# Transposes of the unit matrix in TensorE's gaps, at the start and the end of a four-layer graph attention kernel

## Chip, cores, metric

The kernel runs on one core of one Trainium2 chip. The metric is the device time of one execution in microseconds, start of the program to its end. The core's engines are TensorE (PE, matmuls; its weight loads are listed as PEld), VectorE (DVE), ScalarE (ACT), GpSimd (POOL) and SyncE (SP, which issues the DMAs). Each runs its own queue of instructions in order and waits for the others by semaphores.

## What is computed

Input are 128 graphs of 128 nodes with 512 features each, x (128, 128, 512) in float32, and their adjacency matrices. Four layers follow each other; each begins with a layer norm and a relu and adds its result to x. Cut to what matters:

```python
# per layer: h = relu(layernorm(x)); x = x + gat(h)
# layers 0 and 1 (weights W, vector a):
Wh = h @ W
e = leaky_relu(s_i[:, :, None] + s_j[:, None, :])     # s_i = Wh @ a1, s_j = Wh @ a2
e = where(adj, e, -big)
out = leaky_relu(softmax(e, axis=1) @ Wh)             # layer 0
out = elu(softmax(e, axis=2) @ Wh)                    # layer 1
# layer 2: scores from h @ W_fc.T, values are h itself: elu(attn @ h)
# layer 3: two attention steps; 4 heads of 256 features, elu, then 1 head of 512
xl = (h @ W1).reshape(B, N, 4, 256)                   # attention per head over the masked graph (with self loops)
h = elu(gat_layer(h, mask, W1, ...)); x = x + gat_layer(h, mask, W2, ...)
```

The program calls the last two parts 3 and 4, so there are five attention steps, 0 to 4, per graph.

## The kernel before

One graph fills the 128 partitions, and the graphs are worked as a pipeline. `in_turns` runs over turns t; in turn t the names g0, g1, g2, ... stand for the graphs t, t-1, t-2, ..., and each engine has a hand-ordered list of steps, `if g0:`, `if g1:`, ..., which it goes through once in every turn. TensorE's list works on attention step 0 of g0, step 1 of g1, step 2 of g2 and the turn of h3 for the next step, step 3 of g3, step 4 of g4. VectorE's, ScalarE's and GpSimd's lists are shifted by one where a step ends in the next turn: on VectorE, L1253 (the mask `m_le0` for g0) stands in the same turn as L1269 (`m_self` of g1, which reads the turned mask in bank `ps_mask`), and ahead of it. The eight PSUM banks are shared by many tiles: `ps_z4`, `ps_hT3` and `ps_z1` are one bank, `ps_z2`, `ps_y1` and `ps_rows3` another.

A matrix product in float32 is written as three products of rounded parts (`product`, L476 to L478: hi x hi, hi x lo, lo x hi; `mix`, L490 to L492, in the same manner). Transposes are `pe.transpose`, a matmul with `eye` as the other operand. Score rows are turned by L547 (step 2, `ps_z2`), L561 (step 1, `ps_z1`), L571 (step 0, `ps_z0`) and L625 (step 4, `ps_z4`); attention matrices by L575, L588, L618 and L674; the mask by L534; h3 by L660. L601 and L612 are the mixes of steps 1 and 0, eight passes each, L669 and L680 those of step 3, L497 the score rows of step 3, L703 its scores.

In the first turns the weights are also prepared: DMAs bring raw weights into tiles that are used later (x3, val3a, val3b, sc3, att3), ScalarE rounds them to w_hi, GpSimd subtracts to get w_lo (L983 for w3, L1086 and L1117 for w4), and VectorE reduces weights against score vectors (`score_vectors`, L1133, and `score_vectors_of_heads`, 32 reductions at L1144). `in_all_rows` (L471) spreads a column of such a vector over all rows.

Of the kernel before, what the change touches and what calls it, by code (L numbers as in the profile page):

```python
# [11 lines left out]
P = 128  # L12
# [53 lines left out]
def gat_layers_kernel(nc, x, adj, w0, a0, w1, a1, wfc, afc, w3, as3, ad3, b3, w4, as4, ad4, b4,  # L66
# [9 lines left out]
    with ExitStack() as ctx:  # L76
# [391 lines left out]
        def _(pe):  # L468
# [24 lines left out]

            def score_rows():
# [6 lines left out]
            def turn(g0, g1, g2, g3, g4, g5, g6, g7):  # L501
# [7 lines left out]
                if g0 and g0.first:  # L509
                    pe.wait_ge(consts_loaded, 48)  # L510
                    pe.wait_ge(v0_dots_done, 8)
                    in_all_rows(ps_v0a, v_f[0], 0).then_inc(pe_setup_done, 1)
# [11 lines left out]
                if g4:  # L524
                    pe.wait_ge(h4a_lo_done, g4.count())
                    product(ps_prod4, h4_hi_a, h4_lo_a, 0, w_hi[4], w_lo[4], 0, 0, C4)

                if g0:
                    pe.wait_ge(mask_le0_done, g0.count())
                    if g0.has_past(1):  # L530
                        pe.wait_ge(mask_self_done, g0.count(back=1))
                    if g0.has_past(4):
                        pe.wait_ge(h4b_lo_done, g0.count(back=4))
                    pe.transpose(ps_mask[:, 0:P], m_le0[:], eye[:]).then_inc(mask_turn_done, 1)  # L534
# [7 lines left out]
                if g4:  # L542
                    product(ps_prod4, h4_hi_a, h4_lo_a, 3, w_hi[4], w_lo[4], 3, 0, C4)

# [14 lines left out]
                if g1:  # L559
                    pe.wait_ge(dots1b_done, g1.count())  # L560
# [5 lines left out]
                if g4:  # L566
                    product(ps_prod4, h4_hi_b, h4_lo_b, 2, w_hi[4], w_lo[4], 6, 0, C4)

# [14 lines left out]
                if g3:  # L583
                    product(ps_prod3a, hT_hi3, hT_lo3, 3, w_hi[3], w_lo[3], 3, 0, C).then_inc(prod3a_3_done, 1)

# [35 lines left out]
                if g4:  # L621
                    pe.wait_ge(dots4b_done, g4.count())
                    if g4.has_next(3):
                        pe.wait_ge(mixT1_lo_done, g4.count(back=-3))
                    pe.transpose(ps_z4[:, 0:P], s4[:, g4.slot, 0:1].broadcast_to([P, P]), eye[:]).then_inc(z4_row_done, 1)  # L625
# [14 lines left out]
                if g0:  # L640
                    pe.wait_ge(mixT0_lo_done, g0.count())
                    if g0.has_past(3):
                        pe.wait_ge(att3_copy_done, g0.count(back=3))
                    product(ps_y0, mix_hi0, mix_lo0, 0, w_hi[0], w_lo[0], 0, 0, 4)
# [10 lines left out]
                if g2:  # L655
                    pe.wait_ge(norm3_done, g2.count())
                    if g2.has_past(2):
                        pe.wait_ge(max4_done, g2.count(back=2))
                    for c in range(C):
# [3 lines left out]
                if g3:  # L663
                    pe.wait_ge(val3b_bias_done, g3.count())
                    pe.wait_ge(att3_copy_done, g3.count())
                    if g3.has_next(3):
                        pe.wait_ge(mask_self_done, g3.count(back=-3))
# [765 lines left out]
```

## Time and profile before

| what | value |
|---|---|
| median of 3 runs | 3225.02 us (3224.83 to 3225.05) |
| profiled execution | 3222.88 us, span of the profile 3221.1 us |
| TensorE matmul busy (PE) | 3134.9 us, 97% of the span, 17312 instructions |
| weight loads (PEld) | 2626.2 us, 82% |
| VectorE / ScalarE / GpSimd busy | 2647.4 (82%) / 2526.8 (78%) / 1659.0 (52%) us |
| TensorE's share of the chain that ended last | 96% |
| PE, busy tenths in 40 slices | first slice 2, last 7, second 8, all others 9 |
| TensorE's granted clock in 40 slices | 8 tenths in the first two and the last, 9 or more in all others |

Busy time of a matmul includes its tail, during which the next one already runs; the start-to-start distance is what one costs in a stream. The granted clock is given as a share of 2.4 GHz: 1.00 is 2.4 GHz and 0.50 is 1.2 GHz. The profile names an idle time's releaser by the semaphore events. A slice is 80.5 us.

### The profile page before, as it was taken

The page shows a single profiled execution, that of the slowest core. Times are in us where ns is not written, and L with a number is a line of the kernel's source. Part 1 is how long each engine was busy: PE and PEld are TensorE (multiplying, and loading weights), DVE is VectorE, ACT ScalarE, POOL GpSimd, SP SyncE. Part 2 cuts the span into 40 slices and gives each one's busy share as a digit, 9 for nine tenths or more (in the row PEclk, how much of TensorE's full clock was granted, in tenths as well). Part 3 has the DMA queues.
Part 4 walks back from the last instruction along what each step waited for, and adds up shares of the span by engine and source line. Part 5 has one row for each costly group of instructions (what it writes and reads, how often), then busy time and mean ns, then how long its engine had stood idle before and what let it go on. Part 6 is the DMA issues. An engine that isn't in the chain of part 4 may idle for free.

```text
span 3221.1 us, 55704 instructions
## 1 busy us (share of the span) xinstructions
PE 3134.9 (97%) x17312; PEld 2626.2 (82%) x17312; DVE 2647.4 (82%) x8429; ACT 2526.8 (78%) x6552; POOL 1659.0 (52%) x2967
## 2 busy tenths in 40 slices
PE   2899999999999999999999999999999999999997
PEld 2688888888888888888888888888888888888886
DVE  7688888888888888888888888888888888888885
ACT  3778878887887887887887887788788788788784
POOL 5455555555555555545545555555555555554552
PEclk8899999999999999999999999999999999999998
DMA  3000000000000000000000000000000000000000
GB/s 129 22 27 26 23 27 24 25 27 23 27 27 23 26 27 23 26 27 23 26 23 27 26 23 27 24 26 27 23 26 27 23 26 27 23 26 26 25 19 17
DMA packets 60071, 88.91 MB, mean 28 GB/s; under 512 B 6624, under 2 KB 23136, under 8 KB 59776
## 3 DMA queue, kind: packets, MB, share of 16 engines
q1 hardware_dynamic: 59776, 85.35, 8.4%
q8 instruction: 139, 2.28, 0.3%
q14 instruction: 156, 1.28, 0.1%
HBM read 51.77 MB, written 33.55 MB: 26 GB/s over the span
## 4 chain that ended last, share of the span: by engine, by line
PE 96%; DVE 2%; ACT 1%; POOL 0%; DMA 0%; issue 0%; SPq 0%; DVEq 0%; ACTq 0%
PE ps_bank L476 22%; PE ps_bank L478 22%; PE ps_bank L477 22%; PE ps_bank L601 4%; PE ps_bank L669 4%; PE ps_bank L680 4%; PE ps_bank L612 4%; PE ps_bank L497 2%; PE ps_bank L490 2%; PE ps_bank L491 2%; PE ps_bank L492 2%; PE ps_bank L660 2%; PE ps_bank L618 2%; PE ps_bank L703 1%; DVE sb_h L1144 1%; DVE sb_h L1133 1%
## 5 line engine op out<-in xcount | busy, mean ns | idle before, releaser
L1078 POOL TENSOR_TENSOR sb_val_lo<-sb_h,sb_val_hi 128x512 fp32r<-128x512 f32 x128 | 165.1, 1290 | 669.5 <-DVE sb_s L1378 661.5
L476 PE MATMUL ps_bank<-sb_w_hi,sb_hT_hi 128*128 128x512 f32 x1024 | 422.2, 412 | 0.0
L476 PE MATMUL ps_bank<-sb_w_hi,sb_mix_hi 128*128 128x512 f32 x1024 | 415.7, 406 | 1.9 <-DVE sb_mix_lo L1213 1.6
L478 PE MATMUL ps_bank<-sb_w_hi,sb_hT_lo 128*128 128x512 f32 x1024 | 404.7, 395 | 0.0
L478 PE MATMUL ps_bank<-sb_w_hi,sb_mix_lo 128*128 128x512 f32 x1024 | 404.6, 395 | 0.0
L477 PE MATMUL ps_bank<-sb_w_lo,sb_hT_hi 128*128 128x512 f32 x1024 | 404.0, 395 | 0.0
L477 PE MATMUL ps_bank<-sb_w_lo,sb_mix_hi 128*128 128x512 f32 x1024 | 403.8, 394 | 0.0
L1094 POOL TENSOR_TENSOR sb_h<-sb_x,sb_h 128x512 f32<-128x512 f32 x128 | 163.9, 1281 | 274.7 <-ACT sb_h L853 274.7
L897 ACT ACTIVATE sb_h<-ps_bank 128x512 f32<-128x512 f32 x128 | 76.6, 598 | 247.6 <-PE ps_bank L478 247.6
L476 PE MATMUL ps_bank<-sb_w_hi,sb_h_hi_b 128*128 128x512 f32 x512 | 234.4, 458 | 0.0
L478 PEld LDWEIGHTS ps_bank<-sb_w_hi,sb_mix_lo 128*128 128x128 f32 x1024 | 191.9, 187 | 47.1
L478 PEld LDWEIGHTS ps_bank<-sb_w_hi,sb_hT_lo 128*128 128x128 f32 x1024 | 192.3, 188 | 46.3
L476 PEld LDWEIGHTS ps_bank<-sb_w_hi,sb_mix_hi 128*128 128x128 f32 x1024 | 192.3, 188 | 42.9 <-DVE sb_mix_lo L1213 1.8
L477 PEld LDWEIGHTS ps_bank<-sb_w_lo,sb_mix_hi 128*128 128x128 f32 x1024 | 192.5, 188 | 40.9
L477 PEld LDWEIGHTS ps_bank<-sb_w_lo,sb_hT_hi 128*128 128x128 f32 x1024 | 193.3, 189 | 34.0
L1277 DVE SCALAR_TENSOR_TENSOR sb_x<-ps_bank,sb_h 128x512 f32<-128x512 f32 x128 | 88.5, 692 | 159.1 <-POOL sb_h L1006 159.1
L476 PEld LDWEIGHTS ps_bank<-sb_w_hi,sb_hT_hi 128*128 128x128 f32 x1024 | 193.6, 189 | 28.3
L476 PE MATMUL ps_bank<-sb_w_hi,sb_h_hi_a 128*128 128x512 f32 x512 | 213.5, 417 | 2.3 <-DVE sb_h_lo_a L1338 2.3
L477 PE MATMUL ps_bank<-sb_w_lo,sb_h_hi_a 128*128 128x512 f32 x512 | 202.9, 396 | 0.0
L478 PE MATMUL ps_bank<-sb_w_hi,sb_h_lo_a 128*128 128x512 f32 x512 | 202.6, 396 | 0.0
L478 PE MATMUL ps_bank<-sb_w_hi,sb_h_lo_b 128*128 128x512 f32 x512 | 202.1, 395 | 0.0
L477 PE MATMUL ps_bank<-sb_w_lo,sb_h_hi_b 128*128 128x512 f32 x512 | 202.0, 395 | 0.0
(246 smaller groups left out, 10497.5 us busy)
## 6 DMA issues: line engine op xcount, KB each, us to landing
sb_x<-in_x SPq DMA_DIRECT2D x128, 256.0 KB, 2.7
out<-sb_x SPq DMA_DIRECT2D x128, 256.0 KB, 2.0
sb_adj_i<-in_adj SPq DMA_DIRECT2D x128, 64.0 KB, 2.1
sb_x<-in_w SPq DMA_DIRECT2D x3, 1024.0 KB, 5.7
sb_sc<-in_w SPq DMA_DIRECT2D x3, 256.0 KB, 6.3
sb_att<-in_w SPq DMA_DIRECT2D x3, 256.0 KB, 6.1
sb_val3a<-in_w SPq DMA_DIRECT2D x3, 256.0 KB, 5.9
sb_val3b<-in_w SPq DMA_DIRECT2D x3, 256.0 KB, 6.2
```

What stands on the lines that cost most here:

```text
L476: pe.matmul(dst[:], a, wh[:, k, q * F:(q + 1) * F], start=(k == 0), stop=False)
L477: pe.matmul(dst[:], a, wl[:, k, q * F:(q + 1) * F], start=False, stop=False)
L478: return pe.matmul(dst[:], b, wh[:, k, q * F:(q + 1) * F], start=False, stop=(k == n - 1))
L490: pe.matmul(dst[:], att_hi[:], val_hi[:], start=True, stop=False)
L601: mm = pe.matmul(ps_mixT1[:, c * P:(c + 1) * P], h1[:, c * P:(c + 1) * P], att1[:], start=True, stop=True)
L612: mm = pe.matmul(ps_mixT0[:, c * P:(c + 1) * P], h0[:, c * P:(c + 1) * P], sc0[:], start=True, stop=True)
L669: mm = pe.matmul(ps_mix3b[:, f * P:(f + 1) * P], val3b[:, f * P:(f + 1) * P], att3[:, 2 + f // 2, :], start=True, stop=True)
L680: mm = pe.matmul(ps_mix3a[:, f * P:(f + 1) * P], val3a[:, f * P:(f + 1) * P], att3[:, 0 + f // 2, :], start=True, stop=True)
L897: act.activation(h1[:], ps_y1[:], ACT.Relu, scale=-1.0).then_inc(neg1_done, 1)
L1078: pool.tensor_tensor(val_lo2[:], h2[:], val_hi2[:].bitcast(F32), ALU.subtract).then_inc(val2_lo_done, 1)
L1094: pool.tensor_tensor(h2[:], x2[:, g2.slot, :], h2[:], ALU.add).then_inc(resid2_done, 1)
L1277: dve.scalar_tensor_tensor(out=x2[:, g2.slot, :], in0=ps_y1[:], scalar=0.0, in1=h1[:], op0=ALU.max, op1=ALU.add).then_inc(x2_sum_done, 1)
```

## The change

A helper `keep_warm(dst, n)` issues n transposes of the unit matrix into the first 128 columns of a bank. At fourteen places of TensorE's list it is called ahead of a wait for data, each for a few graphs only; elsewhere n is 0 and nothing is issued. Where the bank must first be released by another engine, that wait is written ahead of the transposes: some are waits that stood behind the data's wait and move ahead of it, some are new (`x2_sum_done`, `max3_done`, `max1_done`). In one place (`ps_y4`) the transposes stand behind the wait for data. In all, 478 transposes are added. On ScalarE the activation of `v_b[2][:, 1]` now also counts `act_setup_done`, and the values that later steps wait for are one higher (those lines are left out below); two waits of one step are swapped.

```diff
@@ -491,6 +491,11 @@
                 pe.matmul(dst[:], att_hi[:], val_lo[:], start=False, stop=False)
                 return pe.matmul(dst[:], att_lo[:], val_hi[:], start=False, stop=True)
 
+            def keep_warm(dst, n):
+
+                for _ in range(n):
+                    pe.transpose(dst[:, 0:P], eye[:], eye[:])
+
             def score_rows():
                 for c in range(C):
                     for part in (hT_hi3, hT_lo3):
@@ -508,6 +513,9 @@
 
                 if g0 and g0.first:
                     pe.wait_ge(consts_loaded, 48)
+                    keep_warm(ps_v0a, 23)
+
+                if g0 and g0.first:
                     pe.wait_ge(v0_dots_done, 8)
                     in_all_rows(ps_v0a, v_f[0], 0).then_inc(pe_setup_done, 1)
 
@@ -522,15 +530,21 @@
                     in_all_rows(ps_v2a, v_f[2], 0).then_inc(pe_setup_done, 1)
 
                 if g4:
+                    keep_warm(ps_prod4, {127: 16}.get(g4.index, 0))
+
+                if g4:
                     pe.wait_ge(h4a_lo_done, g4.count())
                     product(ps_prod4, h4_hi_a, h4_lo_a, 0, w_hi[4], w_lo[4], 0, 0, C4)
 
                 if g0:
-                    pe.wait_ge(mask_le0_done, g0.count())
                     if g0.has_past(1):
                         pe.wait_ge(mask_self_done, g0.count(back=1))
                     if g0.has_past(4):
                         pe.wait_ge(h4b_lo_done, g0.count(back=4))
+                    keep_warm(ps_mask, {1: 119}.get(g0.index, 0))
+
+                if g0:
+                    pe.wait_ge(mask_le0_done, g0.count())
                     pe.transpose(ps_mask[:, 0:P], m_le0[:], eye[:]).then_inc(mask_turn_done, 1)
 
                 if g4:
@@ -541,6 +555,12 @@
 
                 if g4:
                     product(ps_prod4, h4_hi_a, h4_lo_a, 3, w_hi[4], w_lo[4], 3, 0, C4)
+
+                if g2:
+                    pe.wait_ge(x2_sum_done, g2.count())
+                    if g2.has_past(1):
+                        pe.wait_ge(max3_done, g2.count(back=1))
+                    keep_warm(ps_z2, {0: 65, 1: 16}.get(g2.index, 0))
 
                 if g2:
                     pe.wait_ge(dots2b_done, g2.count())
@@ -557,6 +577,11 @@
                     product(ps_prod3b, hT_hi3, hT_lo3, 2, w_hi[3], w_lo[3], 2, 1, C)
 
                 if g1:
+                    if g1.first:
+                        pe.wait_ge(act_setup_done, 11)
+                    keep_warm(ps_z1, {0: 28, 1: 6}.get(g1.index, 0))
+
+                if g1:
                     pe.wait_ge(dots1b_done, g1.count())
                     pe.transpose(ps_z1[:, 0:P], s1[:, g1.slot, 0:1].broadcast_to([P, P]), eye[:]).then_inc(z1_row_done, 1)
 
@@ -567,6 +592,9 @@
                     product(ps_prod4, h4_hi_b, h4_lo_b, 2, w_hi[4], w_lo[4], 6, 0, C4)
 
                 if g0:
+                    keep_warm(ps_z0, {0: 62, 1: 6, 2: 9, 3: 4}.get(g0.index, 0))
+
+                if g0:
                     pe.wait_ge(dots0b_done, g0.count())
                     pe.transpose(ps_z0[:, 0:P], s0[:, g0.slot, 0:1].broadcast_to([P, P]), eye[:]).then_inc(z0_row_done, 1)
 
@@ -582,6 +610,10 @@
 
                 if g3:
                     product(ps_prod3a, hT_hi3, hT_lo3, 3, w_hi[3], w_lo[3], 3, 0, C).then_inc(prod3a_3_done, 1)
+
+                if g1:
+                    pe.wait_ge(max1_done, g1.count())
+                    keep_warm(ps_att1, {0: 15, 1: 4}.get(g1.index, 0))
 
                 if g1:
                     pe.wait_ge(attn1_done, g1.count())
@@ -619,9 +651,12 @@
                     mm.then_inc(att3_turn_done, 1)
 
                 if g4:
-                    pe.wait_ge(dots4b_done, g4.count())
                     if g4.has_next(3):
                         pe.wait_ge(mixT1_lo_done, g4.count(back=-3))
+                    keep_warm(ps_z4, {127: 10}.get(g4.index, 0))
+
+                if g4:
+                    pe.wait_ge(dots4b_done, g4.count())
                     pe.transpose(ps_z4[:, 0:P], s4[:, g4.slot, 0:1].broadcast_to([P, P]), eye[:]).then_inc(z4_row_done, 1)
 
                 if g1:
@@ -638,9 +673,12 @@
                     product(ps_y1, mix_hi1, mix_lo1, 3, w_hi[1], w_lo[1], 3, 0, 4).then_inc(prod1_3_done, 1)
 
                 if g0:
-                    pe.wait_ge(mixT0_lo_done, g0.count())
                     if g0.has_past(3):
                         pe.wait_ge(att3_copy_done, g0.count(back=3))
+                    keep_warm(ps_y0, {0: 11}.get(g0.index, 0))
+
+                if g0:
+                    pe.wait_ge(mixT0_lo_done, g0.count())
                     product(ps_y0, mix_hi0, mix_lo0, 0, w_hi[0], w_lo[0], 0, 0, 4)
 
                 if g0:
@@ -653,21 +691,30 @@
                     product(ps_y0, mix_hi0, mix_lo0, 3, w_hi[0], w_lo[0], 3, 0, 4).then_inc(prod0_3_done, 1)
 
                 if g2:
-                    pe.wait_ge(norm3_done, g2.count())
                     if g2.has_past(2):
                         pe.wait_ge(max4_done, g2.count(back=2))
+                    keep_warm(ps_hT3, {126: 16, 127: 38}.get(g2.index, 0))
+
+                if g2:
+                    pe.wait_ge(norm3_done, g2.count())
                     for c in range(C):
                         mm = pe.transpose(ps_hT3[:, c * P:(c + 1) * P], h3[:, c * P:(c + 1) * P], eye[:])
                     mm.then_inc(h3_turn_done, 1)
 
                 if g3:
+                    if g3.has_next(3):
+                        pe.wait_ge(mask_self_done, g3.count(back=-3))
+                    keep_warm(ps_mix3b, {127: 6}.get(g3.index, 0))
+
+                if g3:
                     pe.wait_ge(val3b_bias_done, g3.count())
                     pe.wait_ge(att3_copy_done, g3.count())
-                    if g3.has_next(3):
-                        pe.wait_ge(mask_self_done, g3.count(back=-3))
                     for f in range(C):
                         mm = pe.matmul(ps_mix3b[:, f * P:(f + 1) * P], val3b[:, f * P:(f + 1) * P], att3[:, 2 + f // 2, :], start=True, stop=True)
                     mm.then_inc(mix3b_done, 1)
+
+                if g4:
+                    keep_warm(ps_att4, {127: 10}.get(g4.index, 0))
 
                 if g4:
                     pe.wait_ge(exp4_done, g4.count())
@@ -681,6 +728,11 @@
                     mm.then_inc(mix3a_done, 1)
 
                 if g2:
+                    if g2.has_next(1):
+                        pe.wait_ge(x2_sum_done, g2.count(back=-1))
+                    keep_warm(ps_rows3, {0: 10}.get(g2.index, 0))
+
+                if g2:
                     pe.wait_ge(hT3_lo_done, g2.count())
                     score_rows().then_inc(rows3_sum_done, 1)
 
@@ -692,6 +744,9 @@
 
                 if g4:
                     pe.wait_ge(att4_lo_done, g4.count())
+                    keep_warm(ps_y4, {127: 4}.get(g4.index, 0))
+
+                if g4:
                     mix(ps_y4, att_hi4, att_lo4, val_hi4, val_lo4).then_inc(mix4_done, 1)
 
                 if g2:
@@ -723,8 +778,8 @@
                     act.activation(v_b[0][:, 0, :], ps_v0a[:], ACT.Copy).then_inc(act_setup_done, 1)
 
                 if g0 and g0.first:
+                    act.wait_ge(pe_setup_done, 3)
                     act.wait_ge(act_setup_done, 2)
-                    act.wait_ge(pe_setup_done, 3)
                     act.activation(v_b[0][:, 1, :], ps_v0b[:], ACT.Copy)
 
                 if g0 and g0.first:
@@ -749,7 +804,7 @@
                     act.activation(h4_hi_a[:], ps_mix3a[:], ACT.Copy, bias=-1.0).then_inc(h4a_hi_done, 1)
 
                 if g1 and g1.first:
-                    act.activation(v_b[2][:, 1, :], ps_v2b[:], ACT.Copy)
+                    act.activation(v_b[2][:, 1, :], ps_v2b[:], ACT.Copy).then_inc(act_setup_done, 1)
 
                 if g1 and g1.first:
                     act.activation(v_b[1][:, 1, :], ps_v1b[:], ACT.Copy)
...
```

## Rows read from the trace of the kernel before

**Rows 1.** TensorE groups by line: xcount | busy us, mean ns | idle before.
```profile
L534 PE MATMUL ps_bank<-sb_eye,sb_m_le 128*128 128x128 f32 x128 | 35.1, 274 | 16.6 <-DVE sb_m_self L1269 16.6
```

**Rows 2.** Timeline of TensorE, 55 to 60 us: start, duration, line, [idle before <-releaser].
```profile
55.13 0.45 PE L534 MATMUL ps_bank<-sb_eye,sb_m_le 128*128 128x128 f32 x1 [16.56 <-DVE sb_m_self L1269]
59.59 0.48 PE L561 MATMUL ps_bank<-sb_eye,sb_s 128*128 128x128 f32 x1 [4.01 <-DVE sb_s L1365]
```

**Rows 3.** Timeline of TensorE, one turn of h3 at full clock.
```profile
122.90 0.60 PE L660 MATMUL ps_bank<-sb_eye,sb_h 128*128 128x128 f32 x4
```

**Rows 4.** Timeline of TensorE and VectorE, around the last two turns of h3.
```profile
3158.18 0.66 PE L660 MATMUL ps_bank<-sb_eye,sb_h 128*128 128x128 f32 x4 [2.39 <-ACT sb_h L920]
3160.49 0.30 PE L497 MATMUL ps_bank<-sb_hT_hi,sb_v_r 128*72 128x128 f32 x1
...
3178.56 0.28 DVE L1264 CUSTOM_DVE_ANT_0 sb_sc<-ps_bank,sb_m_self 128x128 f32<-128x128 f32 x1
...
3180.24 1.11 PE L660 MATMUL ps_bank<-sb_eye,sb_h 128*128 128x128 f32 x4 [5.38 <-ACT sb_h L920]
3184.22 0.30 PE L497 MATMUL ps_bank<-sb_hT_hi,sb_v_r 128*72 128x128 f32 x1
```

**Rows 5.** Stretch of 0.25 us: length, PE busy, granted clock, DMA share, GB/s.
```profile
115.00:115.25 0.25, 0.25 (x4) 0.62 0.00 0
```

**Rows 6.** Timeline of VectorE and TensorE in turns 2 and 3.
```profile
75.26 0.69 DVE L1277 SCALAR_TENSOR_TENSOR sb_x<-ps_bank,sb_h 128x512 f32<-128x512 f32 x1 [5.19 <-POOL sb_h L1006]
...
82.86 0.48 PE L547 MATMUL ps_bank<-sb_eye,sb_s 128*128 128x128 f32 x1 [9.07 <-DVE sb_s L1357]
...
92.48 0.50 PE L476 MATMUL ps_bank<-sb_w_hi,sb_mix_hi 128*128 128x512 f32 x1 [0.35 <-DVE sb_mix_lo L1205]
...
105.43 0.29 DVE L1348 CUSTOM_DVE_ANT_0 sb_sc<-ps_bank,sb_m_self 128x128 f32<-128x128 f32 x1
...
107.13 0.32 PE L547 MATMUL ps_bank<-sb_eye,sb_s 128*128 128x128 f32 x1 [2.33 <-DVE sb_s L1357]
110.08 0.48 PE L571 MATMUL ps_bank<-sb_eye,sb_s 128*128 128x128 f32 x1 [0.73 <-DVE sb_s L1378]
115.98 1.05 PE L612 MATMUL ps_bank<-sb_sc,sb_h 128*128 128x128 f32 x8
```

**Rows 7.** Timeline of VectorE, 54 to 55 us: the masks.
```profile
54.57 0.21 DVE L1253 TENSOR_SCALAR sb_m_le<-sb_adj_i 128x128 f32<-128x128 int32 x1
54.71 0.28 DVE L1269 TENSOR_TENSOR sb_m_self<-ps_bank,sb_noteye 128x128 f32<-128x128 f32 x1
```

**Rows 8.** Timeline of VectorE and GpSimd, 33 to 39 us.
```profile
33.36 4.81 POOL L983 TENSOR_TENSOR sb_w_lo<-sb_x,sb_w_hi 128x2048 fp32r<-128x2048 f32 x1 [4.99 <-ACT sb_w_hi L857]
...
35.42 3.03 DVE L1144 CUSTOM_DVE_ANT_0 sb_h<-sb_x,sb_bias 128x256 f32<-128x256 f32 x1 [0.31 <-DMA sb_att<-in_w]
```

**Rows 9.** Timeline of GpSimd, TensorE and ScalarE in turn 1.
```profile
62.34 4.51 POOL L1086 TENSOR_TENSOR sb_w_lo<-sb_x,sb_w_hi 128x2048 fp32r<-128x2048 f32 x1 [4.99 <-ACT sb_w_hi L805]
...
64.34 2.07 PE L601 MATMUL ps_bank<-sb_att,sb_h 128*128 128x128 f32 x8 [0.37 <-ACT sb_att L833]
...
68.37 0.63 ACT L866 ACTIVATE sb_w_hi<-sb_val3a 128x512 fp32r<-128x512 f32 x1
```

**Rows 10.** The chain that ended last: start, step to the next, what.
```profile
3205.11 0.43 PE ps_bank L477
...
3208.88 0.24 PE ps_bank L476
```

**Rows 11.** Timeline of TensorE, 29 to 36 us.
```profile
29.26 1.91 PE L471 MATMUL ps_bank<-sb_eye,sb_v_f 128*128 128x128 f32 x8
31.54 1.97 PE L612 MATMUL ps_bank<-sb_sc,sb_h 128*128 128x128 f32 x8 [0.37 <-ACT sb_sc L845]
35.07 0.51 PE L476 MATMUL ps_bank<-sb_w_hi,sb_mix_hi 128*128 128x512 f32 x1 [1.57 <-DVE sb_mix_lo L1213]
```

More of the change, by code:

```diff
@@ L868, in turn @@
                 if g1 and g1.first:
-                    act.wait_ge(act_setup_done, 12)
+                    act.wait_ge(act_setup_done, 13)
                     act.wait_ge(w4_loaded, 64)
@@ L877, in turn @@
                 if g1 and g1.first:
-                    act.wait_ge(act_setup_done, 13)
+                    act.wait_ge(act_setup_done, 14)
                     act.wait_ge(w4_loaded, 64)
@@ L886, in turn @@
                 if g1 and g1.first:
-                    act.wait_ge(act_setup_done, 14)
+                    act.wait_ge(act_setup_done, 15)
                     act.wait_ge(w4_loaded, 64)
@@ L1084, in turn @@
                 if g1 and g1.first:
-                    pool.wait_ge(act_setup_done, 11)
+                    pool.wait_ge(act_setup_done, 12)
                     pool.tensor_tensor(w_lo[4][:, 0:4, :], x3[:], w_hi[4][:, 0:4, :].bitcast(F32), ALU.subtract).then_inc(pool_setup_done, 1)
@@ L1115, in turn @@
                 if g1 and g1.first:
-                    pool.wait_ge(act_setup_done, 15)
+                    pool.wait_ge(act_setup_done, 16)
                     pool.tensor_tensor(w_lo[4][:, 4, :], val3a[:], w_hi[4][:, 4, :].bitcast(F32), ALU.subtract).then_inc(pool_setup_done, 1)
```

## The prediction

> **What bounds the kernel now.** I read the page first: TensorE is busy for 3134.9 of 3221.1 us, at full clock but for the first and last slices. So the middle is bound by TensorE and the change, which adds work to TensorE alone, can only act in the ramp of the first four graphs and in the drain of the last two. Then I read TensorE's timeline in these two stretches. In each idle gap I asked what ends the wait, and whether the new transposes can start when the gap starts or only when the bank that they write comes free. Last I looked up that release on VectorE's timeline. All times are from the profiled run.
>
> **The waits that move.** In every graph the bank's waits now stand ahead of the data's wait, and a few are new (`x2_sum_done`, `max3_done`, `max1_done`). Each comes from an instruction that stands on VectorE ahead of the one that makes the data, or feeds it, so nobody waits longer in the steady state. L534 carries three waits, and its 128 executions sat idle for 16.6 us in all, 16.56 of it in one [rows 1, 2]: 127 waits cost nothing. I take 0; the other side, some ns for each of 500 waits, would be a few us and goes into the range. ScalarE's swapped waits and the count raised by one cost nothing either: the value 11 is reached before 44 us and first asked for after 55.
>
> **Pace.** Four transposes in 0.60 us, the last 0.27: 0.11 us each at full clock [rows 3]. Four cold ones in 1.11, the last about 0.48: 0.21 each [rows 4]. How soon the clock rises once TensorE works without a break: from 110.08 until about 115.1 is 5.0 us [rows 5, 6]; from 3180.24 it is less than 4.0, since at 3184.22 the steps are short again [rows 4]. I take 4.5, with 3.5 and 7 as ends (the dense stretch before 115.1 began a little before 110.08).
>
> **The mask of graph 1: 119 transposes.** The gap before L534 ends at 55.13, and its releaser is L1269, the very instruction that frees the mask's bank (`mask_self_done` of graph 0) [rows 2]. On VectorE L1253, which makes the data, runs at 54.57, and L1269 after it, at 54.71 [rows 7]. The new block waits for L1269 and not for L1253. So it can't fill the 16.56 us gap: it starts behind it, at 55.1, with the data already there and a cold clock. It takes 4.5 us for 21.4 transposes and 97.6 x 0.11 = 10.7 for the others: 15.2 (14.7 to 16.4). L534 then adds 0.1 and the 28 transposes ahead of graph 0's z1 row 3.1, so that L561 starts at 55.1 + 18.4 = 73.5 instead of 59.59: 13.9 late. Behind L561 are queued ScalarE's Prelu and, in ScalarE's order, the conversion of w4, then GpSimd's L1086; nothing of that runs ahead. The term is **+13.9** (13.4 to 15.1).
>
> **Graph 0's start.** 23 transposes before the first v0 rows end near 19 instead of 17.4, which moves ScalarE's and GpSimd's set-up by some 0.8 us. What it moves in the end is the loop L1144 on VectorE. Its first instruction took 3.03 us and ended at 38.45, just behind GpSimd's L983 (33.36 + 4.81 = 38.17) [rows 8]; a start 0.8 later would end there too. The 62 transposes ahead of z0 end before 28.9, when the data come. I take 0 (-0.2 to +0.8).
>
> **What a warm clock gives back in the ramp.** *Turn 1*: eight passes of L601 take 2.07 us [rows 9]; at 0.11 they need 1.05. With L561 and L588 shorter by 0.2 each and L612 in part, TensorE gains over 2 us, but ScalarE's L866 (68.37) also waits for L1086, which ended at 66.85 [rows 9] and itself starts 0.2 earlier: 1.5 + 0.2 = **-1.7**. *Turn 2*: 65 transposes wait for L1277, which ends at 75.95 [rows 6]; 7.15 us later is 83.1, against L547 at 82.86. L547 is shorter by 0.2, so nothing is lost. Then L588 0.2, three products 3 x 0.19 = 0.6 (0.43 cold, 0.24 warm [rows 10]) and L601 0.75 come before the product at 92.48 [rows 6]: **-1.55**. *Turn 3*: 16 transposes wait for the last L1348, done at 105.75; they end at 107.5, L547 was at 107.13 [rows 6]: +0.35. If the clock then holds, the chain from 110.08 to L612 at 115.98 [rows 6] loses six products at 0.19, eight passes at 0.1 and three transposes at 0.1, 2.25; I leave 0.4 of it to ScalarE's steps between: -1.85, together **-1.5**.
>
> **The drain.** The 38 transposes ahead of h3's turn of graph 127 wait for `max4_done` of graph 125: L1264 at 3178.56, done at 3178.86 [rows 4]. The gap began at 3174.85, so the clock is cold by then. 4.5 us cover 21.4, the rest takes 1.8: 6.3, to 3185.2, where L660 was at 3180.24: +4.95 (4.5 to 6). In return L660 to L497 takes 3160.49 - 3158.18 = 2.31 as one turn earlier and not 3184.22 - 3180.24 = 3.98 [rows 4]: -1.65. Net **+3.3**. The last layer's products of graph 127 get 16 transposes that fit into their gap of 2.3 us: seven cold products become warm, 7 x 0.19 and 0.15 for the first, **-1.5** [rows 10]. At the very end z4's and att4's ten each fit; L674 and three products shorten by 0.85, and four transposes behind `att4_lo_done`, where the data are ready, cost 0.44: **-0.4**.
>
> **Sum**: 13.9 - 1.7 - 1.55 - 1.5 + 3.3 - 1.5 - 0.4 = +10.55 us. The profiled run took 3222.88 us (span 3221.1), so it becomes 3233.4; the median of the runs, 3225.02, stands 2.1 higher, and the forecast by it is **3235.6 us**, +0.33%. Its own range is 3233 to 3240: the ends above, and 1.5 more if the clock falls in turn 3 as it did before.
>
> **Do transposes wake the clock at all?** In graph 0 eight transposes (29.26 to 31.17) and eight passes of L612 (31.54 to 33.51, cold) came before a product at 35.07 with the warm length of 0.51 [rows 11]. Here under 2 us of ordinary matmuls and as much of transposes raised the clock; the other rises above followed 3.5 us and more of work that was mostly matmuls. So the rows speak for yes. The Trainium skill ("TensorE: Matmul & The Clock Gate", Part 4: PE-mode transpose) says that the full clock doesn't engage for transposes, since they don't count as busy in the same way. By that rule the result is the first rival's; the rows of graph 0 speak against it.
>
> **Rivals.** *Transposes don't raise the clock.* Then 119 take 25.0 us and the 29 behind them 6.1: L561 26.6 late with nothing given back. The 65 take 1.7 us warm and 10.5 cold, 5.2 over; the 16 of turn 3 2.0 over; graph 0's 62 need 13.0 in a gap of 8.6, of which 2 may hide behind L983, 2 over; the 38 take 8.0, 6.6 over; 1 for the small blocks. Sum +43: 3268. For it: no stretch of transposes alone is in the trace. Chance 0.12.
> *The clock rises in the blocks, but not between them*: turns 1 to 3 keep their cold matmuls and only the delay remains, 10.55 + 4.75 = +15.3: 3240.3. For it: before, turn 3 was cold from 110.08 to 115.1 though only short gaps lay ahead of it [rows 5, 6]. Against it: just there the new transposes stand. Chance 0.12.
> *The other side: the banks are free early.* If the mask's bank were released well before 55, the 119 would lie in the gap, with the 28 inside the 4.0 us before L561 [rows 2], and h3's 38 (4.2 us warm) in their 5.4. Then only gains remain: -1.7 - 1.55 - 1.5 - 1.65 - 1.5 - 0.4 = -8.3: 3216.7. It decides from a start of the 119 at or before 43 us (59.6 - 3.2 - 13.1); each us later costs one, and at about 51 the change breaks even. Against it: L1269 stands behind the whole loop L1144 on VectorE and reads that bank at 54.71 [rows 7]. For it only that a releaser in the profile is inferred. Chance 0.04.
>
> **How the numbers follow.** The forecast's case has 0.70, the rivals 0.12, 0.12 and 0.04, and 0.02 is for what I don't see. The forecast's own range and the second rival hold 0.8 together, which gives 3231.5 to 3243. A measurement of this kernel tells about 0.2%, 6.5 us, from no change. The forecast's case lies 4 us beyond that on the slow side, so nearly all of it is slower, as are the first two rivals: slower 0.90, within 0.05, faster 0.05.
>
> **What would show it.** In the new profile the gap before the mask's block still ends at 55.1, the block lasts about 15 us with a step from 0.21 to 0.11 us inside, and L561's transpose starts near 73.5; x2's sum of graph 0 comes 12.3 us later than 75.26; the granted clock stays at 1.00 from there through turn 3; ahead of h3's last turn a block of 6 us starts where L1264 ends. I am wrong if the mask's block starts before 45, if its steps stay at 0.21 to its end, or if the middle of the run is longer than before.

## The result, and the profile after

The changed kernel took 3232.53 us (median of 14 runs, 3230.95 to 3233.53) against 3225.02 for the kernel before (14 runs, 3223.83 to 3227.06): a ratio of 1.0022, interval 1.0014 to 1.0030. It is slower by 0.2%, clear of the noise but small; that is the side forecast, inside the range (3231.5 to 3243) and 3.1 us under the predicted 3235.6. The profiled execution took 3231.38 us with a span of 3229.6, 8.5 more than before in both.

The page of the kernel after: busy time of TensorE, then the clock that it was granted in 40 slices, then the mask's turn in the groups (count | busy us, mean ns | idle before it).

```profile
PE 3178.6 (98%) x17790; PEld 2673.6 (83%) x17790; DVE 2644.2 (82%) x8429; ACT 2526.8 (78%) x6552; POOL 1659.6 (51%) x2967
PEclk8999999999999999999999999999999999999999
...
L548 PE MATMUL ps_bank<-sb_eye,sb_m_le 128*128 128x128 f32 x128 | 34.7, 271 | 0.0
L497 PE MATMUL ps_bank<-sb_eye 128*128 128x128 f32 x478 | 62.6, 293 | 25.2 <-DVE sb_m_self L1324 16.5 <-DVE sb_mn L1319 4.7 <-DVE sb_x L1332 2.1
```

TensorE has 478 instructions more and is 43.7 us busier (3178.6 - 3134.9), but the span grew by 8.5 us alone: most unit transposes lie in gaps, and matmuls behind them run faster. The idle time of the mask's turn (16.6 us, [rows 1]) is gone from its line and stands, unchanged, ahead of the unit transposes: 16.5 us, with the same releaser, `m_self` (L1269 before, L1324 now). That one row holds the case: the block didn't fill the gap, it queued behind it.

TensorE's timeline around graph 1's mask (start, duration, line, count, [idle before <-releaser]):

```profile
54.17 16.01 PE L497 MATMUL ps_bank<-sb_eye 128*128 128x128 f32 x119 [16.47 <-DVE sb_m_self L1324]
70.01 0.27 PE L548 MATMUL ps_bank<-sb_eye,sb_m_le 128*128 128x128 f32 x1
70.12 3.22 PE L497 MATMUL ps_bank<-sb_eye 128*128 128x128 f32 x28
73.18 0.27 PE L586 MATMUL ps_bank<-sb_eye,sb_s 128*128 128x128 f32 x1
```

and the granted clock (last but two) in stretches of the same time; the columns are length, busy time and count of TensorE, of its weight loads, of VectorE, ScalarE and GpSimd, the clock, DMA share, GB/s:

```profile
56.00:58.00 2.00, 2.00 (x11) 2.00 (x10) 0.73 (x3) 1.52 (x2) 0.41 (x3) 0.50 1.03 393
58.00:60.00 2.00, 2.00 (x12) 2.00 (x11) 1.97 (x6) 0.00 (x0) 0.00 (x0) 0.51 1.03 361
60.00:62.00 2.00, 2.00 (x20) 2.00 (x19) 0.01 (x2) 0.00 (x0) 0.00 (x0) 1.00 1.03 383
```

z1's row (L586) starts at 73.18 where it started at 59.59 [rows 2]. The clock stands at its lower level (1.2 GHz, 0.50) when the block starts and rises to the upper one (2.4 GHz) close to 60, with nothing but transposes on TensorE: 5.8 us after the block's start the steps go from 0.21 to 0.11 us. ScalarE and GpSimd idle beside the block from 58 on (0.00 in the stretches shown), as they wait for z1's row. The clock stays up from there: 1.00 granted in the stretch 60 to 133, which is through turn 3, as forecast.

The second late block, ahead of graph 127's h3 turn:

```profile
3186.58 6.00 PE L497 MATMUL ps_bank<-sb_eye 128*128 128x128 f32 x38 [4.04 <-DVE sb_mn L1319]
3192.41 0.60 PE L701 MATMUL ps_bank<-sb_eye,sb_h 128*128 128x128 f32 x4
...
3194.66 0.30 PE L502 MATMUL ps_bank<-sb_hT_hi,sb_v_r 128*72 128x128 f32 x1
```

It starts where VectorE's max4 of graph 125 ends (L1319 now, L1264 in [rows 4]); the h3 turn behind it takes 0.60 instead of 1.11, and the score rows start 2.25 us behind it instead of 3.98.

With marks that both traces have, the 8.5 us split like this (times in us; "step" is the time from the mark above):

| from the mark above to | before: at, step | after: at, step | difference | predicted |
|---|---|---|---|---|
| end of the gap ahead of graph 1's mask | 55.13 | 54.17 | -0.96 | 0 |
| z1's row of graph 0 | 59.59, 4.46 | 73.18, 19.01 | +14.55 | +13.9 |
| x2's sum of graph 0 | 75.26, 15.67 | 87.26, 14.08 | -1.59 | -1.7 |
| h3 turn of graph 0 | 98.18, 22.92 | 108.69, 21.43 | -1.49 | -1.55 |
| h3 turn of graph 1 | 122.90, 24.72 | 132.17, 23.48 | -1.24 | -1.5 |
| h3 turn of graph 126 | 3158.18, 3035.28 | 3165.89, 3033.72 | -1.56 | 0 |
| h3 turn of graph 127 | 3180.24, 22.06 | 3192.41, 26.52 | +4.46 | +4.95 |
| end of the span | 3221.1, 40.86 | 3229.6, 37.19 | -3.67 | -3.55 |
| sum | | | +8.50 | +10.55 |

Two lines cost 19.0 us, the others give 10.5 back. Each line is read from one trace on either side, and the two lines of turns 2 and 3 are the least sure singly: without any added transposes in those turns they took 22.92 and 24.72 us in the kernel before, 22.13 and 25.76 in `waits_only`, 23.06 and 24.70 in `v0a_only` (both below), depending on when the clock fell. Their sum is steadier, 47.6 to 47.9 against 44.9 in the kernel after, a gain of 2.7 to 3.0 (3.05 predicted).

### The profile page after: what moved, and what is told of

Same layout as the page of the kernel before. It is cut to its first block, busy times and chain, and to the rows that moved or that the text cites. A ratio compares the mean times of both kernels' runs of the same rounds, so it can differ in the third digit from the quotient of the medians.

```text
span 3229.6 us, 57035 instructions
## 1 busy us (share of the span) xinstructions
PE 3178.6 (98%) x17790; PEld 2673.6 (83%) x17790; DVE 2644.2 (82%) x8429; ACT 2526.8 (78%) x6552; POOL 1659.6 (51%) x2967
## 3 DMA queue, kind: packets, MB, share of 16 engines
q14 instruction: 157, 1.28, 0.1%
## 4 chain that ended last, share of the span: by engine, by line
PE 97%; DVE 1%; ACT 1%; POOL 0%; DMA 0%; issue 0%; SPq 0%; DVEq 0%; ACTq 0%
PE ps_bank L476 22%; PE ps_bank L478 22%; PE ps_bank L477 22%; PE ps_bank L713 4%; PE ps_bank L727 4%; PE ps_bank L633 4%; PE ps_bank L644 3%; PE ps_bank L502 2%; PE ps_bank L491 2%; PE ps_bank L490 2%; PE ps_bank L492 2%; PE ps_bank L701 2%; PE ps_bank L650 2%; PE ps_bank L497 1%; PE ps_bank L758 1%; DVE sb_h L1199 1%
```

## The experiments

Each ran beside the kernel before on the same chip; a ratio is always to that. "Offset" is the start of h3's turn less that in the trace of the kernel before (98.18, 122.90, 3158.18 and 3180.24 for graphs 0, 1, 126 and 127). Theory: what costs is the place of two blocks, behind a bank's late release, and not their number; the rest gains. Rivals: the delay is hidden or lies elsewhere; the moved waits matter; the gains come from somewhere else.

**The mask's 119 left out** (kernel `no_mask`).

```diff
-                    keep_warm(ps_mask, {1: 119}.get(g0.index, 0))
+                    keep_warm(ps_mask, 0)
```

> The changed kernel without the 119 transposes ahead of graph 1's mask; all other blocks stay. Theory (the block starts only when VectorE has released the bank, with the data already there, and pushes everything behind it): the 28 transposes ahead of z1 now start near 54.3 with a cold clock and take 5 to 6 us, so z1's transpose starts near 60.0 instead of 73.2, and the median falls by 13 us, to about 3219.4. Rival (the added transposes cost nothing in that gap and the time is lost elsewhere, in the steady turns or in the drain): z1's transpose may move, but the later part takes it back and the median stays within 2 us of 3232.5.

3220.44 us, ratio 0.9989 (0.9980 to 0.9999); the kernel before on this chip 3223.57. The offset at graph 1 is -3.59 where the changed kernel has +9.27: the block costs 12.9 us there. Not all of it is kept to the end: the difference is 11.9 at graph 126 (-4.19 against 7.71) and 10.8 at the end of the span (3218.8 against 3229.6), some 2 us less than expected. One of these 2 is lost in the middle, where the changed kernel gains 1.56 on the kernel before and this one 0.60. The other is lost at h3's block of graph 127, which is in both kernels but found the clock down already here:

```profile
3174.68 7.06 PE L497 MATMUL ps_bank<-sb_eye 128*128 128x128 f32 x38 [4.04 <-DVE sb_mn L1319]
```

It took 7.06 us and not 6.00, and the offset rises there by 5.5 us, from -4.19 to 1.34, and not by 4.46. Another thing went otherwise than expected:

```profile
73.48 8.98 PE L497 MATMUL ps_bank<-sb_eye 128*128 128x128 f32 x65 [1.88 <-DVE sb_x L1332]
82.30 0.27 PE L567 MATMUL ps_bank<-sb_eye,sb_s 128*128 128x128 f32 x1
...
79.60 0.69 DVE L1412 CUSTOM_DVE_ANT_0 sb_junk_b<-sb_h,sb_v_b 128x512 f32<-128x512 f32 x1
```

The 65 transposes took 8.98 us (7.32 in the changed kernel), and z2's row (L567) stood 2.0 us behind VectorE's dots (79.60 + 0.69): the block itself had become the bound there.

**The 119 moved ahead of the wait** (`mask_early`), into a bank that is free since the set-up.

```diff
+                if g0 and g0.index == 1:
+                    pe.wait_ge(act_setup_done, 2)
+                    keep_warm(ps_y2, 119)
...
-                    keep_warm(ps_mask, {1: 119}.get(g0.index, 0))
```

> The changed kernel with the same 119 transposes, written into another bank (the one of v0a, long free) and ahead of the wait for the mask's bank. Theory (the place costs, not the number): they run from about 37.5 to 50.6 at full clock inside the gap that ends at 54.2; the clock is still full for the 28 ahead of z1, which end near 57.4, and z1's transpose starts when its data come, near 58.7: 14.5 us earlier than in the changed kernel; median about 3218.0, which is 7 under the kernel before. Rival (119 transposes more on the engine that bounds the kernel cost their 13 us wherever they stand): median within 2 us of 3232.5.

3219.92 us, 0.9988 (0.9978 to 0.9997). The same 119 transposes, 17 us earlier:

```profile
36.75 13.15 PE L497 MATMUL ps_bank<-sb_eye 128*128 128x128 f32 x119
54.64 0.47 PE L551 MATMUL ps_bank<-sb_eye,sb_m_le 128*128 128x128 f32 x1 [4.73 <-DVE sb_m_self L1327]
54.90 5.78 PE L497 MATMUL ps_bank<-sb_eye 128*128 128x128 f32 x28
60.52 0.27 PE L589 MATMUL ps_bank<-sb_eye,sb_s 128*128 128x128 f32 x1
```

The offset at graph 1 is -3.38, 12.65 under the changed kernel: the number is the same and the cost is gone, so the place was the cause. At the end of the span 11.1 us of it are left (3218.5 against 3229.6), of the 14.5 expected: 1.8 went at z1's row (below), the others as in `no_mask`, 0.5 in the middle and 1.0 at h3's block, whose 38 took 7.03 us here. The first mechanism of the prediction is shown. The row came 1.8 later than expected, since the block ended at 49.9 and the clock fell in the 4.7 us gap (0.65 in the stretch 53 to 54), so the 28 ran cold: 5.78 us.

**h3's 38 left out** (`no_h3`), the 119 kept where the change has them.

```diff
-                    keep_warm(ps_hT3, {126: 16, 127: 38}.get(g2.index, 0))
+                    keep_warm(ps_hT3, {126: 16}.get(g2.index, 0))
```

> The changed kernel without the 38 transposes ahead of h3's turn of graph 127. Theory (they start behind the release of the bank, 1.4 us before the data): h3's turn starts 4.4 us earlier, but runs cold and loses 1.7 up to the score rows: 2.8 us less, median about 3229.7. Rival (the cold clock in the drain costs more than the block: without it the products of the last layer start cold too): no change or slower than 3232.5.

3229.14 us, 1.0018 (1.0008 to 1.0027). The offset goes from 8.06 at graph 126 to 8.12 at 127, where the changed kernel's rises by 4.46; from there to the end it takes 39.44 us (3227.8 - 3188.36) and not 37.19. So the block costs 4.4 to 4.5 and gives 2.25 back, net 2.2; the spans differ by 1.8 (0.35 of it was already there at graph 126), and the intervals of the two ratios overlap, so this rests on the traces. Against the kernel before, the step from h3's turn to the score rows goes from 3.98 [rows 4] to 2.25, which is 1.73; here, where the clock rose later, it took 4.37 (3192.73 - 3188.36).

**The 38 moved ahead of the wait** (`h3_early`).

```diff
+                if g2 and g2.index == 127:
+                    pe.wait_ge(val3a_bias_done, 127)
+                    keep_warm(ps_prod3a, 38)
...
-                    keep_warm(ps_hT3, {126: 16, 127: 38}.get(g2.index, 0))
+                    keep_warm(ps_hT3, {126: 16}.get(g2.index, 0))
```

> The changed kernel with one edit: the 38 ahead of graph 127's h3 turn are written into product 3a's bank and stand ahead of the wait for VectorE's max4, where TensorE had been idle since 3182 (they take some 6 us there), and so end before max4 does; the 119 ahead of graph 1's mask stay. Theory A (the block's place costs, not its size): h3's turn of graph 127 loses its 4.46 us step against graph 126, and the whole kernel is 3 to 4.5 us faster than the changed one, 3228 to 3229.5, ratio to the kernel before 1.0010. Theory B: without a late h3 turn of 127 the end is bounded elsewhere (the turn of 126 or the last attention), as the kernel without the 38 gained only 1.8 us of 4.46: then 3230.5 or more, ratio 1.0017.

3226.94 us, 1.0012 (1.0004 to 1.0021), the kernel before on this chip 3222.97.

```profile
3182.31 4.31 PE L497 MATMUL ps_bank<-sb_eye 128*128 128x128 f32 x38
3187.96 0.63 PE L705 MATMUL ps_bank<-sb_eye,sb_h 128*128 128x128 f32 x4 [1.33 <-ACT sb_h L979]
...
3190.24 0.30 PE L502 MATMUL ps_bank<-sb_hT_hi,sb_v_r 128*72 128x128 f32 x1
```

Placed here the block finds the clock up (4.31 us for 38) and is over before the data come; the 1.33 us gap doesn't let the clock fall. Offsets 7.63 and 7.72: nothing is lost, and from h3's turn to the end it takes 37.1 us. It keeps the gain without the cost, 4.5 us of span under the changed kernel (3225.1 against 3229.6), and the ratio is the expected one (1.0010) within 0.0002: theory A.

**The waits alone** (`waits_only`): every count is zero, none of the 478 is left.

> The changed kernel with every count set to zero: no unit transpose is left, only the waits that the change moved or added on TensorE's queue (in all 128 turns). The prediction costed them at 0. Theory A: they cost 0 and the kernel is the kernel before, ratio 1.000 within 0.001, h3's turn of graph 1 and of graph 126 both within 0.5 us of the kernel before. Theory B: the changed kernel's offset to the kernel before shrank by 1.56 us between graph 1 and graph 126 because of the waits (0.012 us a turn); then this one shows the same slope, graph 126 some 1.5 us ahead of graph 1's offset, ratio 0.9995. Theory C, each wait costs issue time: 6 waits a turn at 0.01 us or so give some +5 us, ratio 1.0015 or more.

3223.47 us, 0.9999 (0.9991 to 1.0008). The moved and new waits cost nothing that can be measured, as the prediction took. Its offset falls by 0.37 from graph 1 (0.74) to 126 (0.37), the least of all ten kernels of this section; the others have 0.60 to 1.18 and the changed one 1.56. So the waits aren't the reason for the middle's -1.56: theory B falls, and C with it. At graph 1 the offset is 0.74, over the expected 0.5: here the clock was at 0.50 from 106 to 116 and not from 108.4 to 115.2, as in the kernel before, and turn 3 took 25.76 and not 24.72.

**Only v0's 23** (`v0a_only`): all counts zero but those ahead of the first v0 rows.

```diff
                     pe.wait_ge(consts_loaded, 48)
                     keep_warm(ps_v0a, 23)
```

> The changed kernel with every count at zero but the 23 ahead of v0's rows (at 14.32 us of the changed kernel). The changed kernel had VectorE's m_self at 53.83 instead of 54.71. Theory A: those 23 delay v0's rows, so ScalarE's setup step and with it GpSimd's setting of w_lo[1] start 1.1 us later (23.00 instead of 21.91), VectorE gets one more operation in at 0.68 us ahead of the slowed ones of 1.7 us, and 0.9 us are gained at m_self; then this kernel shows m_self at 53.8, and h3's turn of graph 1 0.9 us before that of the kernel with the waits alone. Theory B: the gain came from z0's 62 (a warm clock for z0's row and v1's rows); then m_self stands at 54.6 to 54.8 here and h3's turn of graph 1 at the kernel before's 122.90 within 0.2.

3221.77 us, 0.9996 (0.9986 to 1.0005), which by itself is no difference. The trace tells more: m_self at 53.68, 1.1 us before `waits_only` (54.79), offset -0.79 at graph 1. So these 23 alone are enough for the gain of turn 0 (0.96 in the kernel after). Only this mark is a fair one: behind it the two traces also differ by the clock (0.47 at h3's turn of graph 0, 1.53 at graph 1). First the kernel after, GpSimd and VectorE side by side:

```profile
23.00 1.28 POOL L1137 TENSOR_TENSOR sb_w_lo<-sb_val3a,sb_w_hi 128x512 fp32r<-128x512 f32 x1 [1.65 <-ACT sb_w_hi L827]
24.36 1.61 POOL L1156 TENSOR_TENSOR sb_w_lo<-sb_val3b,sb_w_hi 128x512 fp32r<-128x512 f32 x1
...
22.44 0.68 DVE L1188 CUSTOM_DVE_ANT_0 sb_h<-sb_att,sb_a_b 128x512 f32<-128x512 f32 x1
23.05 1.78 DVE L1188 CUSTOM_DVE_ANT_0 sb_h<-sb_att,sb_a_b 128x512 f32<-128x512 f32 x1
```

and `waits_only`, whose GpSimd starts the same set at 21.99:

```profile
21.99 1.53 POOL L1137 TENSOR_TENSOR sb_w_lo<-sb_val3a,sb_w_hi 128x512 fp32r<-128x512 f32 x1 [0.74 <-ACT sb_w_hi L827]
...
22.33 1.74 DVE L1188 CUSTOM_DVE_ANT_0 sb_h<-sb_att,sb_a_b 128x512 f32<-128x512 f32 x1
24.00 1.74 DVE L1188 CUSTOM_DVE_ANT_0 sb_h<-sb_att,sb_a_b 128x512 f32<-128x512 f32 x1
```

VectorE's instruction takes 0.68 us alone and 1.7 beside GpSimd's. A later start of GpSimd lets one more through at 0.68, z0's dots end earlier, and with them GpSimd's 2048-wide w_lo operation (L983 of [rows 8]), beside which VectorE's first head is slow:

| kernel | GpSimd's set starts | z0's row | w_lo operation ends | m_self |
|---|---|---|---|---|
| before | 21.91 | 28.99 | 38.17 | 54.71 |
| `waits_only` | 21.99 | 29.14 | 38.29 | 54.79 |
| `both_early_150` (below) | 21.93 | 28.85 | 37.90 | 54.47 |
| `v0a_only` | 22.75 | 28.02 | 37.18 | 53.68 |
| after | 23.00 | 28.26 | 37.27 | 53.83 |

The third row has all the 23 and 62, but its 23 started earlier and ran faster (13.86, 4.38 us; 14.32, 4.99 in the kernel after), GpSimd started early, and three quarters of the gain are missing. Theory A stands as to where the gain comes from, but the way from GpSimd's operation to m_self is not the whole of it. Between them stands VectorE's loop of 32 reductions (L1144, L1199 in the kernel after). In all twelve traces m_self starts 16.3 to 16.4 us behind the second of these; what moves is when the first is done, and that one waits for two things. One is GpSimd's operation beside it. The other, by the releaser that the profile names, is a DMA of weights (sb_att<-in_w): in the kernel before it waited for that until 35.42 [rows 8], and in the kernel after

```profile
36.99 0.57 DVE L1199 CUSTOM_DVE_ANT_0 sb_h<-sb_x,sb_bias 128x256 f32<-128x256 f32 x1 [2.76 <-DMA sb_att<-in_w]
```

until 36.99, 0.28 us before GpSimd's operation ended. Four kernels that give VectorE and GpSimd the same work up to here as the kernel after show what that means. In `no_mask`, `no_h3`, `h3_early` and `mask_early` the operation ended earlier, at 36.22 to 36.62, but the DMA released the loop at 36.76, 37.19, 37.45 and 37.38, and m_self stands at 53.61, 54.01, 54.29 and 54.30. So in the nine kernels with a late GpSimd the gain against the kernel before lies anywhere from 0.4 to 1.3 us (m_self at 54.30 to 53.44), and in these four the DMA's arrival is its limit; why the DMA arrives when it does was not looked into.

**Both blocks early** (`both_early`): the edits of `mask_early` and `h3_early` together, and y4's four left out.

> Both blocks early: the 119 as in the run with the mask's block moved; h3's 38 into the bank of layer 3's first product, which VectorE has read by then, ahead of the wait for max4 of graph 125; and no transposes behind the wait for att4_lo. Theory: the first move is worth 14.5 us, h3's 4.5 (turn starts with its data and warm), the four transposes 0.4: median about 3213.1, 12 us under the kernel before. Rival (the warm clock in the ramp is not worth what was read from single rows, waits of ScalarE and GpSimd take it back): 3219 or more.

3213.55 us against 3223.57, 0.9970 (0.9959 to 0.9981), faster than both kernels by a little (0.3% against the kernel before). Offsets: -4.50 at graph 1, -5.46 at 126, -5.39 at 127. This is what the change brings where it really fills gaps.

**150 instead of 119** (`both_early_150`), to close the gap in which the clock fell.

> The kernel with both blocks early, with 150 instead of 119 unit transposes ahead of graph 1's mask wait. With 119 the block ends 4.7 us before the mask's turn, the clock has fallen by then (0.47 granted) and z1's 28 take 4.9 us instead of 28 x 0.11 = 3.1. Theory A: 31 more at 0.11 us close 3.4 us of the gap, the clock is still 1.00 at the mask's turn, z1's row comes 1.0 to 1.8 us earlier, and the whole is 1 to 1.5 us faster than with 119: ratio to the kernel before 0.9965. Theory B: z1's row is then bound by VectorE's dots and nothing is gained: ratio 0.997. Theory C: the longer block ends behind the mask's wait (if the clock rises later) and delays the mask's turn: each us late is 1 us lost.

3214.17 us, 0.9972 (0.9962 to 0.9982). The gap ahead of the mask's turn in `both_early` was 3.76 us; the 4.7 of the expectation is that of `mask_early`. The clock did hold and the 28 took 3.22 us, but z1's row didn't come earlier:

```profile
54.97 3.22 PE L497 MATMUL ps_bank<-sb_eye 128*128 128x128 f32 x28
59.35 0.32 PE L589 MATMUL ps_bank<-sb_eye,sb_s 128*128 128x128 f32 x1 [1.16 <-DVE sb_s L1427]
```

It stood at 59.42 in `both_early`, 4.88 us behind the start of the mask's turn and now 4.55 (59.35 - 54.80): VectorE's dots are the bound, theory B, and the 0.3 only makes up for a later turn 0. x2's sum starts at 73.47 and 73.49. The 1.65 us that are lost at graph 1 (-2.85 against -4.50) all arise in the z2 block behind it. The same stretch in `both_early_150` and then in `both_early`, with the same work ahead of it:

```profile
74.00:78.00 4.00, 3.78 (x23) 3.78 (x24) 3.47 (x7) 0.00 (x0) 2.96 (x6) 0.66 0.25 82
```

```profile
74.00:78.00 4.00, 3.76 (x34) 3.77 (x35) 3.49 (x7) 0.00 (x0) 2.95 (x6) 1.00 0.32 82
```

In the first the clock falls near 75.3, a little over 1 us into the block, after a gap of 1.87 us; in the second it holds behind a gap of 1.86. The 65 took 8.98 and 7.32 us, and z2's row starts at 83.04 and 81.39. I found nothing in the work ahead that tells the two apart.

**50 instead of 65** (`z2_50`; `both_early` otherwise), and **the same without the 119** (`z2_50_no_mask`).

```diff
-                    keep_warm(ps_z2, {0: 65, 1: 16}.get(g2.index, 0))
+                    keep_warm(ps_z2, {0: 50, 1: 16}.get(g2.index, 0))
```

> The kernel with both blocks early (119 ahead of graph 1's mask wait, 38 early for graph 127, y4's four left out), with 50 instead of 65 unit transposes ahead of graph 0's z2 row. In the kernel with 119 early the 65 took 7.32 us and the row came at 81.39, 0.3 after VectorE's dots (80.37 + 0.69); in the one with 150 the clock had fallen over the 1.9 us gap ahead of them, they took 8.98 and the row came at 83.04, 2 us after the dots, with all behind it 1.65 us later. Theory A (the block of 65 is too long and holds the row): with 50 the row stands at most 0.3 us behind the dots, clock fallen or not; h3's turn of graph 1 stands 4.5 to 5 us ahead of the kernel before, the ratio 0.9968, some 0.3 us under the one with 65. Theory B (the 65 keep the clock up for the rows and for turn 1 behind them): 50 leave a cold stretch behind the block and lose 0.5 to 1.5 us.

> As the one before, and the 119 of graph 1's mask are left out altogether (nothing stands in TensorE's 16.5 us gap). Theory A (the 119 are worth nothing at any place, since the 28 ahead of z1's row raise the clock by themselves in time): the same as with the 119 early within 0.5 us at h3's turn of graph 1 and within 0.0003 in the ratio. Theory B (placed early they gain, the prediction's term of 1.2 to 1.7 us for turn 1): this one is 1 to 1.7 us slower at h3's turn of graph 1 than the one before.

3212.47 us, 0.9962 (0.9948 to 0.9975), and 3213.39, 0.9965 (0.9952 to 0.9977), beside 3224.97. By the medians neither differs from `both_early`, as the intervals overlap. In `z2_50`:

```profile
74.45 5.68 PE L497 MATMUL ps_bank<-sb_eye 128*128 128x128 f32 x50 [1.88 <-DVE sb_x L1339]
81.33 0.32 PE L570 MATMUL ps_bank<-sb_eye,sb_s 128*128 128x128 f32 x1 [1.21 <-DVE sb_s L1419]
```

The row now waits for the dots and not for the block. Against 65 the offset at graph 1 is the same (-4.50), as the clock held in both profiled runs; that 50 would save the 1.65 where it falls is argued, not shown. Without the 119 the offset is -4.19, 0.31 less, and m_self alone stands 0.43 later there (53.87 against 53.44): theory A, no worth of the block of 119 can be seen here at its best place. What turn 1 takes, from the mask's turn to x2's sum, hangs on when the clock rises: 18.67 with 150 (it held), 18.95 and 19.94 with 119 (`both_early`, `mask_early`), 19.92 with 119 and 19.77 without (this pair), 18.80 without (`no_mask`). So 119 don't choose between the two levels of this step; 150 might be worth 1 us where the 28 alone are unlucky, but that rests on one trace.

## Why the prediction was right, point by point

- *The block starts behind the gap* (the decisive step). Said: L1269 frees the bank at 55.1, so the 16.56 us gap stays. Measured: the same gap, the same releaser, 54.17. `mask_early` removes the cost with the count unchanged. The rival "the banks are free early" (3216.7) falls; its size was a fair guide to `both_early`, -8.3 predicted and -9.4 measured in span, of which 0.96 lie in the middle, which it did not count.
- *+13.9 for the mask*: +14.55. The step that was mis-sized is the time to the rise of the clock, 4.5 us taken, 5.8 measured; 1.3 us at half pace are 0.65 us, the whole miss.
- *The moved and new waits at 0*: `waits_only` has 0.9999. One sentence of the reasoning was wrong: not every release comes from an instruction ahead of the one that makes the data. For the mask itself L1253 makes the data and L1269, which releases the bank, stands behind it [rows 7]. The price is 0 all the same, as TensorE had to wait for both before and after.
- *Transposes wake the clock*: yes, in the rows above. The first rival (3268) falls. The Trainium skill ("TensorE: Matmul & The Clock Gate", Part 4: PE-mode transpose) has the full clock not engage for transposes. The trace disagrees: 0.50 to 1.00 within a block of 119 transposes. The rows of graph 0 [rows 11] had been the better witness.
- *-1.7, -1.55, -1.5 for turns 1 to 3*: -1.59, -1.49, -1.24, the last two surer as a sum (above). The second rival (3240.3, no gain there) falls too.
- *h3's turn of 127*: +4.46 for 4.95, since the clock rose 3.4 us into the block and not 4.5. Of the way back 1.65 was said and 1.73 measured. Net +2.7 for +3.3. That the forecast was half a us high is this trace's clock: the same block cost 5.5 in `no_mask` and `mask_early`.
- *-1.5 and -0.4 for the last layer*: -3.67 + 1.73 = -1.94, as said.
- *Turn 0 at 0* (-0.2 to +0.8): -0.96, out of its bounds, and the step failed as it was put. I argued that L1144's first instruction ends with GpSimd's L983, at 38.45, whatever starts later. It does end with it in the kernel after, but L983 itself moved: from 33.36 to 32.48. I had followed the delay of the set-up and not what a later GpSimd does to VectorE beside it; and I had not priced the DMA that the same instruction waits for.
- *The middle at 0*: -1.56 over 125 turns. All ten kernels of the experiments are quicker through the middle than the profiled run of the kernel before (by 0.37 to 1.18), `waits_only` among them, so a part of it is probably that one trace of the kernel before, which is argued and not shown. The gain comes bit by bit: the offset of the kernel after is 9.3 at graph 3, 8.8 at 60, 8.5 at 90 and 7.7 at 126. What the remainder is stays open.
- *The median*: before, it stood 2.1 us over the profiled run, after only 1.15. With turn 0, the middle and the smaller terms this is the 3.1 us between 3235.6 and 3232.5. The two terms put at 0 are the largest misses of the sum, -2.5 us together; the +0.65 of the mask takes a little of that back, by luck.

## What to carry to other kernels

Filler work must stand in the queue ahead of the wait that makes the gap, and write where nothing has to be freed: look for what releases the filler, and if it is what releases the work itself, the filler is a delay of its full length. Size a block by when the data come, not by the gap; a block that just fits at full clock holds its row up when the clock falls first. Then try it without the block: here 38 well placed transposes gave some 2 us, and from 119 no gain could be seen.

## What the runs showed of the hardware that I had not expected

- With transposes alone the clock rose after 5.8 us (mask's block), 3.4 us (h3's block; later in `no_mask` and `mask_early`, where the same 38 took 7.06 and 7.03 us and not 6.00) and, in `no_mask`, about 3 us (28 transposes from 54.21, 0.97 granted in the stretch 57 to 58). The one value of 4.5 in the prediction stood for a spread of nearly 3 us.
- It fell after 3.4 us of idle in `mask_early`, held through a gap of 3.76 us to the mask's turn in `both_early` and fell after it (0.78 in 55 to 56), and fell 3 us behind the start of a gap of 1.87 us in `both_early_150` though TensorE worked again from 74.22, while `both_early` kept it through the same gap.
- VectorE's 512-wide instruction with two operands in SBUF took 0.68 us alone and 1.74 beside GpSimd's of 1.6, each ending about 0.5 us after GpSimd's. The Trainium skill ("SBUF — State Buffer", Who interferes with whom) says that a VectorE instruction with two inputs in SBUF contends with a GpSimd instruction that reads SBUF. These rows agree with it; that GpSimd's 1.28 us operation becomes one of 1.6 beside VectorE's shows that both sides pay. A later start on one engine may so be a gain.
